# VectorE products and low parts in instructions of 1024 columns instead of 2048

### What is the reference?

```python
e = jnp.stack([tbl_f[ids[:, f]] for f in range(39)], axis=1)   # 2048 x 39 x 16

def _cin_layer(h, h0, W, b):
    z = jnp.einsum('bhd,bmd->bhmd', h, h0)
    z = z.reshape(z.shape[0], -1, z.shape[-1])
    y = jnp.einsum('oc,bcd->bod', W, z) + b[None, :, None]
    return jax.nn.relu(y)

y0 = _cin_layer(e, e, W0, b0)                       # 39 * 39 products -> 128
next_hidden, direct0 = y0[:, :64, :], y0[:, 64:, :]
direct1 = _cin_layer(next_hidden, e, W1, b1)        # 64 * 39 products -> 128
z = jnp.sum(jnp.concatenate([direct0, direct1], axis=1), axis=-1)
h = jnp.concatenate([z, dense_ctx], axis=1)
h = jnp.maximum(h @ W_top1 + b_top1, 0.0)
h = jnp.maximum(h @ W_top2 + b_top2, 0.0)
y = h @ W_top3
```

### Which lines change?

Each product and each low part of a unit of two gets its own VectorE instruction over 1024 columns; the semaphore is raised by the second of them. Units of one product keep one instruction.

```diff
@@ -699,13 +699,9 @@
             def form(out, unit, left, right):
 
-                def operand(tiles, indices):
-                    if len(set(indices)) == 1:
-                        one = tiles[:, indices[0], :].unsqueeze(1)
-                        return one if len(indices) == 1 else one.broadcast_to([one.shape[0], 2, COLS])
-                    return tiles[:, indices[0]:indices[1] + 1:indices[1] - indices[0], :]
-                nc.vector.tensor_tensor(out[:, 0:len(unit), :], operand(left, [a for a, _ in unit]),
-                                        operand(right, [b for _, b in unit]), ALU.mult).then_inc(units_formed, 1)
+                for n, (a, b) in enumerate(unit):
+                    product = nc.vector.tensor_tensor(out[:, n, :], left[:, a, :], right[:, b, :], ALU.mult)
+                product.then_inc(units_formed, 1)
...
@@ -740,13 +736,13 @@
                     if split_unit is not None:
-                        part = slice(0, len(split_unit))
                         slot = (turn.splits + splits - 1) % NSPLIT
 
                         dve.wait_ge(highs_formed, done.splits + splits)
-                        nc.vector.tensor_tensor(low_ring[0:rows, slot, part, :], whole,
-                                                high_ring[0:rows, slot, part, :].bitcast(F32),
-                                                ALU.subtract).then_inc(lows_formed, 1)
+                        for n in range(len(split_unit)):
+                            low = nc.vector.tensor_tensor(low_ring[0:rows, slot, n, :], whole[:, n, :],
+                                                          high_ring[0:rows, slot, n, :].bitcast(F32), ALU.subtract)
+                        low.then_inc(lows_formed, 1)
```

### What does the profiler show before the change?

How to read it: one execution, slowest core, us unless ns; L and a number is a source line. 1 busy time by engine, 2 the same in 40 slices (tenths; PEclk the granted TensorE clock), 3 DMA queues, 4 the chain that set the end, 5 groups by cost and what they waited for, 6 DMA issues and landing times.

```text
span 1693.8 us, 14023 instructions
## 1 busy us (share of the span) xinstructions
PE 1486.3 (88%) x4320; PEld 817.7 (48%) x4320; DVE 1433.1 (85%) x707; ACT 394.2 (23%) x309; POOL 1144.8 (68%) x642
## 2 busy tenths in 40 slices
PE   0259989698997989699998969999998969999999
PEld 0125545354554545355554535555554535555566
DVE  1258989698996989789998969999998969999973
ACT  0012222122221222112222222222222222222244
POOL 7767868686786868688786868878786868800000
PEclk9979999899998999899999979999999979999999
DMA  2586776556677566657776655787776655776300
GB/s 62 141 206 170 178 196 165 143 123 171 157 172 196 139 157 157 157 141 178 175 189 165 152 144 125 175 196 178 172 190 169 149 146 122 178 193 174 81 1 1
DMA packets 112628, 257.48 MB, mean 152 GB/s; under 512 B 19819, under 2 KB 54336, under 8 KB 112597
## 3 DMA queue, kind: packets, MB, share of 16 engines
q1 hardware_dynamic: 92198, 251.86, 58.3%
q0 software_dynamic: 20416, 5.43, 3.5%
HBM read 236.50 MB, written 20.72 MB: 152 GB/s over the span
## 4 chain that ended last, share of the span: by engine, by line
POOL 62%; issue 13%; PE 10%; DMA 10%; DVE 3%; SPq 0%; POOLq 0%; ACT 0%; ACTq 0%; DVEq 0%
POOL emb L391 62%; DMA emb<-in_tbl,ids_now 5%; PE ps L425 4%; DMA ids_now<-in_ids 4%; DVE unit_ring L707 3%; PE ps L436 2%; DMA x_tiles<-x_rows 1%; PE ps_x L417 1%; PE ps L498 0%; PE ps L499 0%; PE ps L536 0%; PE ps L500 0%; PE ps_x L499 0%; PE ps_x L498 0%; PE ps_x L500 0%
## 5 line engine op out<-in xcount | busy, mean ns | idle before, releaser
L391 POOL DMA_INDIRECT emb<-in_tbl,ids_now x585 | 1086.2, 1857 | 241.1 <-issue 173.7
L425 PE MATMUL ps<-unit_ring,w_sb 128*128 128x512 f32 (+1 forms) x2304 | 1043.5, 605 | 31.5 <-DVE unit_ring L707 28.8
L707 DVE TENSOR_TENSOR unit_ring<-s_tiles,t_tiles 128x2048 f32<-128x2048 f32 x320 | 719.7, 2286 | 134.4 <-PE ps L425 127.8
L425 PEld LDWEIGHTS ps<-unit_ring,w_sb 128*128 128x128 f32 (+1 forms) x2304 | 442.9, 194 | 543.5 <-issue 509.0
L576 ACT ACTIVATE high_ring<-unit_ring 128x2048 fp32r<-128x2048 f32 (+1 forms) x160 | 279.0, 1744 | 843.6 <-DVE unit_ring L707 843.4
L747 DVE TENSOR_TENSOR low_ring<-unit_ring,high_ring 128x2048 fp32r<-128x2048 f32 (+1 forms) x160 | 331.4, 2071 | 5.4 <-ACT high_ring L576 5.4
L707 DVE TENSOR_TENSOR unit_ring<-x_tiles 117x2048 f32<-117x2048 f32 (+1 forms) x128 | 251.1, 2019 | 68.9 <-DMA x_tiles<-x_rows 68.6
L436 PE MATMUL ps<-high_ring,w_high 128*128 128x512 f32 (+1 forms) x576 | 243.0, 503 | 0.0
L436 PE MATMUL ps<-high_ring,w_low 128*128 128x512 f32 (+1 forms) x576 | 179.0, 392 | 0.0
L436 PE MATMUL ps<-low_ring,w_high 128*128 128x512 f32 (+1 forms) x576 | 177.7, 390 | 0.0
L417 PE MATMUL ps_x<-ident_sb,emb 128*128 128x128 f32 (+1 forms) x75 | 17.3, 387 | 161.7 <-DMA emb<-in_tbl,ids_now 161.7
(11 more groups left out here) (43 smaller groups left out, 223.7 us busy)
## 6 DMA issues: line engine op xcount, KB each, us to landing
s_tiles<-x_rows SPq DMA_DIRECT2D x160, 512.0 KB, 14.8
x_tiles<-x_rows SPq DMA_DIRECT2D x160, 468.0 KB
t_tiles<-y_rows SPq DMA_DIRECT2D x128, 512.0 KB, 8.1
emb<-in_tbl,ids_now POOLq DMA_INDIRECT x585
x_rows<-x_stage SPq DMA_DIRECT2D x32, 256.0 KB, 6.9
y_rows<-l_out SPq DMA_DIRECT2D x32, 256.0 KB, 3.0
x_rows<-x_stage SPq DMA_DIRECT2D x16, 128.0 KB, 6.2
x_rows<-x_stage SPq DMA_DIRECT2D x32, 56.0 KB, 6.7
```

The source lines that it names most:

```text
L391: nc.gpsimd.indirect_dma_start(out=to[:, f * D:(f + 1) * D], out_offset=None, in_=tables[f], in_offset=bass.IndirectOffsetOnAxis(ap=ids_of ...
L425: mm = nc.tensor.matmul(acc[:, cols], weights[:, order.index(pair), :], unit_ring[0:rows, slot, n, cols], start=(first and n == 0), stop=( ...
L707: nc.vector.tensor_tensor(out[:, 0:len(unit), :], operand(left, [a for a, _ in unit]), operand(right, [b for _, b in unit]), ALU.mult).the ...
```

### What were the times without the change?

| | us | share of the span |
|---|---|---|
| time, median of 3 runs | 1690.49 (1679.95 to 1693.46) | |
| span of the profiled execution | 1693.8 | |
| TensorE (PE) busy | 1486.3 | 88% |
| VectorE (DVE) busy, 707 instructions | 1433.1 | 85% |
| GpSimd (POOL) busy | 1144.8 | 68% |
| ScalarE (ACT) busy | 394.2 | 23% |
| chain that ended last: gathers on GpSimd, line 391 | | 62% |

### What was expected?

The prediction took the length of GpSimd's gather rounds (39 issues) as the bound. 14 rounds, each 1.3 to 2 us shorter net, save 18 to 28 us, and the last tiles pay about 5: 1670 us expected, range 1637 to 1705.

### What happened to the run time?

Change in run time: -4.7%.

The changed kernel takes 1609.89 us, the median of 4 runs (1608.66 to 1615.73), against 1691.97 us for the kernel before beside it: a ratio of 0.953, 95% interval 0.948 to 0.957.

A forecast was written before the change was run, and what follows sets the result against it.

The forecast's parts named there:

- The reading: GpSimd's gather issues beside two-input VectorE instructions: each asks about 1.24 us after the last end, then waits until an instruction ends.
- every second end: With all instructions at 1024 columns, a gather issue takes every second VectorE end, 2.25 us, against 2.34 us each before.
- the low end of the range: 1637 us, the case of gather issues that catch more than every second end of VectorE's instructions.
- the issues of about 3 us: GpSimd issues of 3.03 us, because a 1024-column VectorE instruction steps by about 1.12 us and ends 0.1 us too early.
- the worth of a round: Per gather round of 39 issues: 3 us less, some 1.3 to 2 us net; 18 to 28 us in 14 rounds.
- VectorE's longer stream: Some 1.5 to 2 us more of VectorE per tile, eating a third to a half of the gather round's gain.
- The last tiles: The final tiles, which have no gathers to shorten, pay about 5 us for the change.
- The way in which it would end slower: VectorE's added 34 x 0.05 us per tile lands on the path in all 16 tiles, gathers gain nothing: 1720 us; chance 0.18.

### Why was the prediction wrong?

The main cause of the measured outcome: GpSimd's gather rounds set the pace of the kernel before, at 97.6 us a tile, because most of a round's 39 indirect DMA issues had to wait for the end of a VectorE instruction with two inputs (1.90 us and more each, against 0.94 with VectorE idle). The change shortened a round to 91.5 us; 14 rounds at 6.1 us less are 86 us, and between the two profiled executions 80 are left net of the rest. With 26 of 39 gathers left out from the third tile on, the 2048-column kernel took 1583.2 us and the 1024-column kernel 1597.4: apart from the gathers, the change costs 14 us. Seen so, full gathers cost 107 us before (1690.5 - 1583.2) and 12.5 us after (1609.9 - 1597.4).

- The reading that an issue asks about 1.24 us after the end that let the last one through, and then waits for an end, held at 2048 and at 1024 columns: issues come every 2.20 us beside instructions that step by 2.20, and every 2.27 us beside instructions that step by 1.135. That is every second end, as forecast (2.25 us), and not more; so what the low end of the range stood for did not happen. It is not the whole rule: with all instructions cut to 512 columns the issues came every 1.25 us, their own speed, and VectorE gave way, stepping by 0.625 us in place of its own 0.602.
- That the gain lies in the issues of about 3 us was right too. They arise where an issue asks just too late for one end and must wait out a whole 2048-column instruction, as behind a 1024-column one that ends 0.1 us too early. There were 5.5 such issues a round, and none after. With the products alone shortened (4.4 long issues a round) the kernel took 1714 us, with the low parts alone (5.6 a round) 1683, both near the 1690 of before: shortened in part, the stream is still mixed. Two things were not in the forecast: 31 of the 77 long issues before stood behind a reduction, and 8 issues of 6 to 7 us came in with the change, so far unexplained. The six rounds without one take 77.9 us of issues, against 86.5 before; as it is, all 14 take 82.4.
- The step that failed is the worth of a round. I forecast 3 us less from the issues and had VectorE's longer stream eat a third to a half of it: 1.3 to 2 us net. Measured were 4.1 us less from the issues (86.5 to 82.4), nothing eaten, and another 2.0 us from the rest of the round (11.1 to 9.1), which the forecast had left as it was; 1.3 us of these are GpSimd's shorter wait for the transposes (83.7 to 65.5 us in 14 waits). The round was a chain of gather, landing, transposition and reload of the indices, and TensorE and VectorE stood idle in its landing: TensorE waited 107 us for gathers in all, beyond the first. With shorter rounds the rows have mostly landed when TensorE comes for them; 18 us are left. VectorE's longer stream, 31 us in all or 1.96 a tile (1433.1 to 1464.5 us busy), came out of its own waiting time, not out of the gain: its wait for TensorE fell from 127.8 to 16.7 us.
- Two smaller terms: the gathers of the first two tiles, which I had left out, gave 7.5 us. The last tiles, said to pay about 5 us, pay 5.9: so much longer is the stretch from the last transposition to the end.
- The way in which it would end slower, VectorE's added time on the path in all tiles, did not happen at 1024 columns. At 512 columns it did, though the gathers gained there too: issues at full speed, VectorE the bound, 1687.9 us.

The Trainium skill, in "SBUF — State Buffer" (section "Who interferes with whom"), says that a VectorE instruction with two SBUF inputs contends with a GpSimd instruction that reads SBUF, and that a reduction never does. The traces agree on both: beside two-input instructions an issue of 1.90 us ends 0.8 us after one of them, and beside a reduction issues take 0.94 us, as alone (one at 955.77 us of the changed kernel, within a reduction from 954.68 to 956.80). The page adds that whichever starts second blocks. Both sides are seen to block: GpSimd at 2048 and 1024 columns, VectorE at 512, where four of its instructions take 2.58 us beside issues and 2.49 without. At 2048 columns VectorE loses next to nothing, 2285 ns an instruction with a third of the gathers and 2286 with all. That the order of starting decides which of the two it is, no run here shows.

### What carries over to other kernels?

Where GpSimd's indirect DMAs run beside a dense stream of two-input VectorE instructions, compare the interval of the issues with the step of that stream. Here they locked to whole steps at 2048 and 1024 columns (2.20 us, and two of 1.135), and an issue that came just too late for an end waited out a whole further instruction, which costs most where long ones are left. At 512 columns the issues ran at their own 1.25 us, and VectorE paid a little for it. When such a queue closes a loop through other engines, count the waits of those engines as part of what it is worth, and use their waiting time to pay for what the change adds. Then find out which engine is next: 512 columns freed GpSimd (54.7 us of issues a round in place of 82.4) and lost 78 us against 1024, because VectorE had become the bound.

### What did the runs show of the hardware?

Cutting a VectorE instruction of float32 operands costs little while the stream is dense: steps of 2.20 us at 2048 columns, 1.135 at 1024 and 0.602 at 512, thus 0.07 us more per 2048 columns for the first cut and 0.14 us more for the second. Beside a stream of indirect DMA issues the 512-column step is 0.625 and the second cut costs 0.23 us; the two longer ones keep their step.

TensorE's granted clock, mean of the span, rose from 0.960 to 0.989 of full speed, between the levels of 1.2 and 2.4 GHz; before, it was 0.86 in the stretch from 1000 to 1050 us, where TensorE had stood still from 994 to 1009. How much that gave back is not shown apart: TensorE's busy time fell by only 8.4 us (1486.3 to 1477.9), and with 512 columns it was 1490.4 at a clock of 0.995.

Left open: in 8 of the 14 rounds after, one issue near the start takes 6.2 to 7.3 us, past four or five ends of 1024-column instructions, up to the next reduction. The reading above does not explain it. The issues of a round with one take 85.8 us in the mean, of a round without 77.9. Such issues (6.7 to 8.2 us) are also in 7 rounds with the products alone shortened and in 12 with all in 512 columns, and in none of the kernel before or with the low parts alone; so they go with shortened products, and no run looked further.

```profile
947.63 0.96 POOL L391 DMA_INDIRECT emb<-in_tbl,ids_now  x1 [2.28 <-DMA ids_now<-in_ids]
948.90 6.57 POOL L391 DMA_INDIRECT emb<-in_tbl,ids_now  x1 [0.30 <-issue]
955.77 0.94 POOL L391 DMA_INDIRECT emb<-in_tbl,ids_now  x1 [0.30 <-issue]
```
